# Two-layer mixture-of-experts tower: expert results stored as whole blocks and gathered by GpSimd

**Profile.** One profiled execution on the slowest core, in us unless ns is written; L12 is line 12 of the kernel. 1 busy time (PEld: TensorE's weight loads), 2 busy tenths in 40 slices (PEclk: granted clock), 3 DMA queues, 4 the chain that ended last, 5 costly groups with the idle time before them and its releaser, 6 DMA issues.

```text
span 921.7 us, 20146 instructions
## 1 busy us (share of the span) xinstructions
PE 653.3 (71%) x5788; PEld 486.0 (53%) x5789; DVE 593.2 (64%) x1648; ACT 397.0 (43%) x828; POOL 497.0 (54%) x712
## 2 busy tenths in 40 slices
PE   2989776776504999999944688877888815998700
PEld 2768453443303888888942345554555414887600
DVE  3468699779752777776742668777666443776516
ACT  1345434223511555555532465666555412555500
POOL 6789590166782676764542213544443462777740
PEclk9989998677556999999986698899787756999955
DMA  6599999311414232212124311122220002333234
GB/s 211 150 334 308 301 291 304 132 38 38 143 43 144 57 100 56 55 54 56 43 64 133 115 47 58 64 65 69 69 63 22 27 32 69 97 96 95 65 104 177
DMA packets 63291, 101.09 MB, mean 110 GB/s; under 512 B 10330, under 2 KB 43870, under 8 KB 62464
## 3 DMA queue, kind: packets, MB, share of 16 engines
q1 hardware_dynamic: 50784, 73.40, 26.1%
q0 software_dynamic: 11696, 26.32, 9.0%
q10 hardware_dynamic: 752, 0.66, 0.4%
HBM read 77.19 MB, written 59.31 MB: 148 GB/s over the span
## 4 chain that ended last, share of the span: by engine, by line
PE 51%; DVE 17%; issue 14%; POOL 10%; ACT 3%; DMA 3%; SPq 1%; DVEq 1%; ACTq 0%; POOLq 0%
PE PS L1487 38%; PE PS L1716 8%; POOL region L468 3%; POOL ybuf L656 2%; PE PS L1527 2%; POOL xbuf L619 2%; PE PS L1685 2%; DVE early L1401 2%; DVE work L1160 2%; DVE h L1310 2%; DMA ybuf<-work 1%; DVE work L1150 1%; DVE work L1153 1%; DVE work L1157 1%; ACT xn L835 1%
## 5 line engine op out<-in xcount | busy, mean ns | idle before, releaser
L656 POOL DMA_INDIRECT ybuf<-work x160 | 172.5, 1078 | 113.8 <-ACT work L882 70.3
L619 POOL DMA_INDIRECT xbuf<-xrow,pos x128 | 136.7, 1068 | 143.0 <-DVE pos L1221 91.5
L1487 PE MATMUL PS<-work,region 128*128 128x256 bf16 (+1 forms) x1472 | 162.3, 340 | 0.0
L869 ACT ACTIVATE work<-PS 128x512 f32<-128x512 f32 x120 | 71.6, 597 | 158.3 <-PE PS L1487 158.3
L1285 DVE TENSOR_TENSOR work<-work,PS 128x512 f32<-128x512 f32 x120 | 82.5, 687 | 70.6 <-PE PS L1487 61.1
L1487 PEld LDWEIGHTS PS<-work,region 128*128 (+1 forms) x1472 | 107.7, 108 | 30.1 <-issue 11.5
L1401 DVE TENSOR_REDUCE early<-PS 128x2 f32<-128x512 f32 x128 | 83.1, 685 | 49.3 <-PE PS L1487 48.2
L1716 PE MATMUL PS<-region,work 128*128 x1440 | 101.0, 221 | 5.5 <-ACT work L882 4.6
L1716 PEld LDWEIGHTS PS<-region,work 128*128 128x128 bf16 x1440 | 88.4, 98 | 12.8 <-issue 8.9
L1290 DVE TENSOR_TENSOR work<-work 128x512 bf16<-128x512 f32 x120 | 87.5, 729 | 1.8 <-ACT work L873 1.7
L1487 PE MATMUL PS<-early 128*128 128x256 f32 x280 | 77.4, 411 | 7.9 <-DVE early L1071 4.5
(11 more groups left out here) (324 smaller groups left out, 1212.6 us busy)
## 6 DMA issues: line engine op xcount, KB each, us to landing
xbuf<-blank SPq DMA_DIRECT2D x2, 16640.0 KB, 95.0
early<-xbuf SPq DMA_DIRECT2D x80, 130.0 KB
region<-ybuf SPq DMA_DIRECT2D x32, 256.0 KB, 4.8
region<-stack_dram SPq DMA_DIRECT2D x90, 64.0 KB, 2.2
region<-w SPq DMA_DIRECT2D x2, 2048.0 KB, 13.9
stack_dram<-HL SPq DMA_DIRECT2D x15, 256.0 KB, 2.1
region<-w POOLq DMA_DIRECT2D x3, 1024.0 KB, 5.6
ybuf<-work POOLq DMA_INDIRECT x160
```

What stands on the lines that cost most here:

```text
L619: pool.indirect_dma_start(flat, bass.IndirectOffsetOnAxis(ap=pos[:, t, k:k + 1], axis=0), xra[:, t, 2 * k:2 * k + SENT], None).then_inc(s_ ...
L656: pool.indirect_dma_start(ybuf, bass.IndirectOffsetOnAxis(ap=dest[:, n, a:a + 1], axis=0), ysb[:, n % 4, a, :], None, bounds_check=2 * CAP ...
L869: act.activation(sg[:, j % 2, :], bank[2 * (j % 2)], ACT.Silu).then_inc(f_sg, 1)
L1487: return pe.matmul(o, lhsT, rhs, start=first, stop=last)
```

**Starting point.**

| what | before |
|---|---|
| median of 3 runs | 921.41 us |
| the profiled execution: its time, its span | 923.52 us, 921.7 us |
| busy: PE, DVE, ACT, POOL | 653.3, 593.2, 397.0, 497.0 us |
| chain that ended last: PE, DVE, issue, POOL | 51%, 17%, 14%, 10% |
| slots of layer 0, 290 to 476 us: PE busy, POOL busy, PE clock | 172.3 us, 114.0 us, 0.99 |
| slots of layer 1, 770 to 860 us: PE busy, POOL busy, PE clock | 82.6 us, 61.3 us, 0.97 |
| 860 to 922 us: PE busy, DVE busy, POOL busy, PE clock | 12.2 us, 26.7 us, 22.4 us, 0.61 |
| SyncE's 40 loads of layer 1: stretch of their issue; waits in it | 91.8 us; 33.3 us in 28 waits |
| scatters of layer 0's chunks 0, 1, 2, 3 start; last of chunk 7 | 178.88, 190.62, 206.47, 222.59; 279.71 us |
| GpSimd between 559.17 and 565.79 us: bias, then idle | 1.26 us, 5.15 us |

**Reference program.**

```python
h = tok_conv(x)                       # embedding rows, 3 taps
h = h + recurrence(layernorm(h))      # complex linear recurrence
h = h + moe(layernorm(h), F=512)      # layer 0
h = h + attention(layernorm(h))       # 8 heads of 16
h = h + moe(layernorm(h), F=256)      # layer 1

def moe(x, F):
    top, idx = top_k(x @ router, 2)
    w = softmax(top)
    return sum(w[k] * ((silu(x @ G[idx[k]]) * (x @ U[idx[k]])) @ D[idx[k]]) for k in (0, 1))
```

**Patch.** Blocks keep their place: a slot's 256 results go as one direct DMA, issued by SyncE, to the same block of `ybuf` that its rows came from in `xbuf`. GpSimd then gathers each chunk's results by the positions that it scattered them to (8 indirect DMAs a chunk, 64 a layer), as soon as the slots are stored that hold rows of the chunks up to this one. For that the slots are put in the order in which the chunks open their blocks, and VectorE counts, per chunk, how many stores of each of four buffers are due. There are 39 slots, not 40; the last ones are spare. The rows have no token numbers any more (512 bytes, not 520). In layer 0 the gathers of chunks 0 to 3 go to the freed `xrow` while the slots run; those of chunks 4 to 7 go where layer 0's weights lay, and so stand after the last slot, in pieces of 4 DMAs between GpSimd's other work of the attention. `xbuf` is shared by both layers; instead of a second `xbuf`, `ybuf` is cleared.

```diff
-SLOTS = 2 * NT * P // SW + E
-ROW = 2 * P + 4
+SLOTS = 2 * NT * P // SW + E - 1
+ROW = 2 * P
...
+                def store(n, slot):
+                    after(sp, f_ye, first + n + 1)
+                    at = sp.value_load(btab[0:1, ds(n, 1)], min_val=0, max_val=E * BL + SPARE - 1)
+                    sp.dma_start(yt[ds(at, 1)].rearrange("q p a f -> (q p) a f"), ysb[:, slot, :, :]
+                                 ).then_inc(f_st[slot], 16)
+
+                def turn(n, slot, more=True):
+                    if more:
+                        after(sp, f_T, first + n + 1)
+                        load(n + 4, slot)
+                    if not isinstance(n, int) or n > 1:
+                        store(n - 2, (slot - 2) % 4)
...
-            def collect(layer, store=False):
-                y = ybuf[0:2 * CAP].rearrange("(k p t) f -> k p t f", k=2, p=P)
-                def fetch(c):
-                    for k in range(2):
-                        sp.dma_start(Y[:, k, c * CH:(c + 1) * CH, :], y[k, :, c * CH:(c + 1) * CH, :]
-                                     ).then_inc(s_res[c % 4], 16)
...
-            def results(layer):
-                t0 = layer * SLOTS
-                if not layer:
-                    pool.wait_ge(s_whi, 2)
-                    pool.wait_ge(s_wlo, 2)
-                    stage(0)
-                    stage(1)
-                for n in range(SLOTS):
-                    if not layer and n < 24:
-                        split_piece(n)
-                    after(pool, f_id, t0 + n + 1)
-                    after(pool, f_ye, t0 + n + 1)
-                    for a in range(2):
-                        pool.indirect_dma_start(ybuf, bass.IndirectOffsetOnAxis(ap=dest[:, n, a:a + 1], axis=0),
-                                                ysb[:, n % 4, a, :], None, bounds_check=2 * CAP - 1, oob_is_err=False
-                                                ).then_inc(f_st[n % 4], 16)
+            def fetch(layer, c, choices=(0, 1)):
+                if c == 0:
+                    pool.wait_ge(s_due, layer + 1)
+                if layer or c < NC // 2:
+                    done = [pool.value_load(due[0:1, layer, 4 * c + j:4 * c + j + 1], min_val=16, max_val=320)
+                            for j in range(4)]
+                    for j in range(4):
+                        pool.wait_ge(f_st[j], done[j])
+                    apart(pool)
+                for k in choices:
+                    for j in range(CH):
+                        t = c * CH + j
+                        y = Y[:, c, k, j, :] if layer or c >= NC // 2 else Y0[:, c, k, j, :]
+                        pool.indirect_dma_start(y, None, ybuf, bass.IndirectOffsetOnAxis(ap=pos[:, t, k:k + 1], axis=0)
+                                                ).then_inc(s_gath[c], 16)
...
-            results(0)
+            pool.wait_ge(s_whi, 2)
+            pool.wait_ge(s_wlo, 2)
+            stage(0)
+            stage(1)
+            for n in range(24):
+                split_piece(n)
+            pool.wait_ge(s_scat, 32 * NT)
+            for c in range(NC // 2):
+                fetch(0, c)
...
+            later_y = [(c, k) for c in range(NC // 2, NC) for k in range(2)]
...
             for i in range(NC):
+                for c, k in later_y[:3] if i == 0 else later_y[3:6] if i == 1 else later_y[4 + i:5 + i]:
+                    fetch(0, c, (k,))
                 if i > 1:
                     dispatch(1, i - 2, (0,))
                 if i > 0:
...
-            results(1)
+            for c in range(NC):
+                fetch(1, c)
...
+            def opened_blocks(r, i):          # DVE, after places() of each chunk
+                q = i % 2
+                after(dve, s_qp, r + 1)
+                if i == 0:
+                    link(dve.memset(opened[:, 1, :], 0.0))
+                link(dve.tensor_tensor(opened[:, q, :].rearrange("p (e j) -> p e j", e=E),
+                                       cnt[:, i + 1, :].unsqueeze(2).to_broadcast([P, E, BL]),
+                                       limit.rearrange("p (e j) -> p e j", e=E), ALU.is_gt))
+                link(dve.tensor_tensor(fresh, opened[:, q, :], opened[:, 1 - q, :], ALU.is_gt))
+                start = (0.0 if i == 0 else ends[:, 0, i - 1:i] if i == NC - 1 else rank[:, i - 1, BL * E - 1:BL * E])
+                link(dve.tensor_tensor_scan(rank[:, i, :], ONES, fresh, start, ALU.mult, ALU.add))
...
             def combine(c, i):
-                after(dve, s_g, NC + c + 1)
+                layer = c // NC
+                dve.wait_ge(s_gath[i], 64 + 128 * (layer + 1))
                 for k in range(2):
                     for j in range(CH):
-                        row = h[:, ds(i * CH + j, 1), :].rearrange("p a f -> p (a f)")
-                        last = dve.scalar_tensor_tensor(
-                            row, Y[:, k, ds(i * CH + j, 1), :].rearrange("p a f -> p (a f)"),
-                            wts[:, k, ds(i * CH + j, 1)], row, ALU.mult, ALU.add)
+                        y = Y[:, i, k, j, :] if layer or i >= NC // 2 else Y0[:, i, k, j, :]
+                        row = h[:, i * CH + j, :]
+                        last = dve.scalar_tensor_tensor(row, y, wts[:, k, i * CH + j:i * CH + j + 1], row, ALU.mult,
+                                                        ALU.add)
                     last.then_inc(s_comb, 1)
                     after(dve, s_comb, 2 * c + k + 1)
...
             ffn_dve(1)
-            with dve.Fori(0, NC) as i:
+            for i in range(NC):
                 combine(NC + i, i)
                 dve.sem_inc(s_fin, 1)
```

More of the change, by code:

```diff
@@ L153, in build @@
         posf = later(2 * CH, F32, "p (t k) -> p t k", k=2)
[L154 to L164, removed]
+        rank = later(NC * BL * E, F32, "p (c n) -> p c n", c=NC)
+        opened = later(2 * BL * E, F32, "p (q n) -> p q n", q=2)
+        fresh = later(BL * E)
+        cnt = sb("cnt", [P, NC + 1, E])
+        spot = sb("spot", [P, 8])
+        ends = sb("ends", [P, 2, NC])
+        passed = sb("passed", [1, NC, 40])
+        stores = sb("stores", [1, NC * 4])
+        due = sb("due", [1, 2, NC * 4], I32)
         mk = sb("mk", [P, CH, E], BF16)
@@ L202, in build @@
         ysb = part(at_ + 4608, 1024, ("p (s a n) -> p s a n", dict(s=4, a=2)))
-        dest = part(at_ + 5632, 2 * SLOTS, ("p (n a) -> p n a", dict(a=2)), I32)
-        xbufs = [nc.dram_tensor(f"xbuf{layer}", [E * CAP, ROW], BF16).ap() for layer in range(2)]
-        ybuf = nc.dram_tensor("ybuf", [2 * CAP, P], F32).ap()
+        xbuf = nc.dram_tensor("xbuf", [E * CAP + SPARE * SW, ROW], BF16).ap()
+        ybuf = nc.dram_tensor("ybuf", [E * CAP + SPARE * SW, P], F32).ap()
         wv_sb = later(P)
@@ L273, in build @@
             "s_state", "s_w2", "s_d21", "s_e21", "s_mk", "s_cnt", "s_pos"))
-        s_zero = [sem("s_zero0"), sem("s_zero1")]
-        s_scat = [sem(f"s_scat{k}") for k in range(3)]
+        s_zero = [sem("s_zerox"), sem("s_zeroy")]
+        s_scat = sem("s_scat")
         s_stg = [sem("s_stg0"), sem("s_stg1")]
@@ L394, in ffn_sync @@
                     load(j, j)
-                with sp.Fori(0, SLOTS // 4 - 1) as b:
+                for j in range(4):
+                    turn(j, j)
+                with sp.Fori(1, SLOTS // 4 - 1) as b:
                     for j in range(4):
-                        after(sp, f_T, first + 4 * b + j + 1)
-                        after(sp, f_id, first + 4 * b + j + 1)
-                        load(4 * b + 4 + j, j)
+                        turn(4 * b + j, j)
+                for n in range(4 * (SLOTS // 4) - 4, SLOTS + 2):
+                    turn(n, n % 4, n + 4 < SLOTS)
                 for j in range(4):
-                    sp.wait_ge(f_st[j], 8 * (first + SLOTS))
+                    sp.wait_ge(f_st[j], 160 * layer + 16 * ((SLOTS + 3 - j) // 4))
+                sp.sem_inc(f_st[3], 16)
+                sp.sem_inc(f_x[3], 16)
             def stack(i):
@@ L448, in _ @@
             ffn_sync(0)
-            collect(0)
-            for i in range(1, NC):
+            for i in range(NC):
                 stack(i)
             ffn_sync(1)
-            collect(1, store=True)
-            finish(NC - 1)
+            for c in range(NC):
+                finish(c)
             sp.wait_ge(s_out, 16 * NC)
@@ L611, in dispatch @@
                 r = layer * NC + c
-                t0 = c * CH
                 after(pool, s_lo, r + 1)
                 after(pool, s_pos, r + 1)
-                flat = xbufs[layer].rearrange("r (w e) -> (r w) e", e=2)
                 for k in choices:
[L618 to L622, removed]
+                    for t in range(c * CH, (c + 1) * CH):
+                        pool.indirect_dma_start(xbuf, bass.IndirectOffsetOnAxis(ap=pos[:, t, k:k + 1], axis=0),
+                                                xrb[:, t, :], None).then_inc(s_scat, 16)
             def stage(m):
@@ L889, in ffn_act @@
                         step(b, j)
-                for j in range(3):
```

(73 more changed lines are left out.)

155 lines of the change are left out of this document (59 added, 96 removed).

**Estimate beforehand.** It took GpSimd's scatters, slower than TensorE, to bound layer 1's slots and end. Sum: 921.4 - 27 (layer 1) - 12 (layer 0) + 9 (costs) = 891 us, 8 times in 10 between 880 and 906.

**Effect.** The kernel now needs 3.3% less time.

| | before | after |
|---|---|---|
| median of 4 runs each (lowest to highest) | 921.71 us (920.23 to 922.87) | 892.33 us (888.30 to 893.31) |
| ratio, 95% interval | | 0.967 (0.964 to 0.971) |
| the profiled execution: its time, its span | 923.52, 921.7 us | 892.71, 890.9 us |

A forecast was written before the change was run, and what follows sets the result against it.

The forecast's parts named there:

- GpSimd's scatters pile up in layer 1: Layer 1's slots: two scatters cost GpSimd 2.57 us a slot against TensorE's 2.44; removing them wins 26 to 28 us.
- 39 slots at TensorE's pace: Layer 1: at 9.75 us for four slots, counted from 800.6, VectorE's last slot work comes near 869.
- 64 gathers cost about 82 us beside the slots: Layer 1: at 1.28 us each, starting after some eight slots near 798, gathers end at about 880 to 888.
- The additions need 2.31 us a chunk plus the gaps: Layer 1's end: additions take 20 us in all, ending near 890 to 893, with the output near 895.
- Behind layer 0's slots 8 us are won: Layer 0: the first addition's wait from 472.5 to 481.6 goes, as chunk 0 is already gathered; 8 us won.
- one slot fewer gives 4: Layer 0's slots: one slot fewer wins another 4 us.
- Block counting and late gathers: Layer 0's early scatters and the attention: VectorE's counting plus 12 gathers before one normalisation cost about 8 to 10 us.
- The strongest way to lose: SyncE, issuing a load and store per slot, sets the pace: well over 4 us a pair, about 930 us; slower 0.04.

**Why the prediction was right, and where it was not.**

The main cause of the measured outcome is that collecting the expert results no longer follows the slots but runs beside them. With layer 1's gathers held back until every slot was stored, and all else as changed, the kernel took 965.46 us instead of 892.33, even more than the 921.71 of before. The number of GpSimd's transfers does not do it, their place does: in the changed kernel they start 33.6 us into the slots. That the order of the slots by chunk is what allows this follows from the code; another order was not run. Layer 0's share of the gain is read from the two traces; no run took it back alone.

Point by point, with stretches of the two profiled executions (spans 921.7 and 890.9 us):

- *GpSimd's scatters pile up in layer 1; scatters, fetch and additions behind the slots are 26 to 28 us to be won.* The mechanism held. From ScalarE's last result to the first addition there were 14.3 us; now the first addition starts 1.8 us ahead of it. From the first addition to the end it is 22.7 us instead of 27.3. That is 16.1 + 4.6 = 20.7 us, and with 2.4 us from the slots themselves 23.1 in all: about 4 less than forecast.

- *39 slots at TensorE's pace put VectorE's last slot work near 869.* This is the step that failed, although the trace shows 868.2: that is luck. The forecast counted from the slots' start in the kernel before (769.4 us), so it meant 99.6 us of slots; measured were 106.5 us from a start at 761.7. An earlier start hid a slower pace. (The slot at 800.6 us from which it counted is the fourteenth by TensorE's transposes, and not the ninth; only so does its 869 follow.) Four slots took about 11.0 us instead of 9.75. So the slots gained nothing from the scatters' leaving: with them, 40 slots had taken 104.8 us to VectorE's last work, at 10.8 us for four in their second half, where ScalarE waited for buffers. SyncE's queue issues the load of a later slot behind a store that waits for ScalarE; result, store, load and landing follow one another before TensorE can transpose. With the store issued one turn later, and nothing else, the slots took 99.65 us and the kernel 887.18. With the block numbers that SyncE needs for its addresses read ahead besides, four slots took 9.67 us, the slots 96.0 and the kernel 883.89. With the numbers read ahead alone there was no gain: 110.6 and 894.51 us. So the order of the queue came first and SyncE's instructions second; together they kept back 10.5 us of the slots, of which 8.4 arrived in the whole time.

- *64 gathers cost about 82 us beside the slots and end by 880 to 888.* The price held, and the end at 884.1 is luck again. Most took 0.94 us and 0.30 between, 1.30 each on average, 83 us in all; two gaps of 4.0 and 2.2 us come on top, the first a wait for a store. But counted from the slots' start the forecast had the first gather at 28.6 us and the end at 110.6 to 118.6; measured were 33.6 and 122.4. The first gather does wait for about eight stores, and these came later at the slower pace. Beside the slots the gathers cost little: with layer 1's gathers held back, VectorE's work in the slots ended after 105.5 us instead of 106.6. They end together with the additions, which is why faster slots give back only part of what they save: with both changes to SyncE's queue the last additions wait 4.45 us for gathers.

- *The additions need 2.31 us a chunk plus the gaps, 20 us in all.* Right: they ran from 868.2 to 888.3 us. It is a gain of its own. In the kernel before, with only the loop over the chunks written out, a chunk took 2.46 us instead of 3.18 and the kernel 916.21 us instead of 921.90.

- *Behind layer 0's slots 8 us are won, one slot fewer gives 4.* 13.4 us instead of 12, in the trace: 4.7 us in the slots themselves and 8.7 behind them. The 8.63 us that the first addition had waited are gone, since chunk 0's last gather had been issued 120 us earlier.

- *Block counting and late gathers cost 8 to 10 us.* 5.8 us between the two profiles, so this term was too large. (Other profiles make the part in the attention smaller still: from layer 0's first addition to layer 1's first copy, two with the attention of before took 287.7 and 288.6 us, five with the changed one 290.4 to 293.4.) The counting is real: about 1.06 us of VectorE's time per chunk, and the starts of layer 0's scatters of chunks 1, 2 and 3 drew 2.7 us further apart. But the slots of layer 0 began at 290.1 instead of 290.0 us, because the first scatter came 2.2 us earlier; why is not shown, and six profiles whose code is the same up to there differ by up to 5.7 us at this point. The 12 late gathers delayed the normalisation behind them by 2.9 us, not by their 15, since most of them fell into time in which GpSimd would have waited for VectorE anyway. The rest of the 5.7 us in the attention is not taken apart: with the gathers spread out the first delay fell to 0.5 us, but by the next to last of the normalisations it had grown back to 5.6, against 6.1 in the changed kernel.

So the sum of 891 us came out at 892.33 because mis-sizings cancel: 4 us too much gain in layer 1 stand against 3 us too much cost and 1.4 us too little gain in layer 0. That the time agrees so closely is luck: the stretch to the first slot alone differs by up to 5.7 us from profile to profile.

- *The strongest way to lose: SyncE becomes the pacemaker, at well over 4 us a pair of load and store, 930 us.* SyncE did become the pacemaker in layer 1, but at about 11.0 / 4 = 2.75 us a pair, 0.3 over TensorE's 2.44. The forecast had the number in hand: 1.5 us of SyncE for each of the 40 loads alone makes about 2.9 a pair, more than 2.44. But it asked only for the case of well over 4 us, and let the sum run at TensorE's pace.

**What to carry to other kernels.**

Work that collects results can be hidden beside the work that makes them if each consumer waits for its own producers; where every consumer waits for all of them, it stands at the end in full (965.46 us here). The producers should then be ordered so that the first consumer's are done early; that part is argued from the code and was not varied here. When a transfer is moved to an in-order queue, look at what stands behind it there: a store that waits for a result delays every load behind it. Here, issuing it one turn later took 6.9 us off the slots and lost nothing in the whole time. An absolute time that agrees is no proof of a step: compare the length of each stretch from its own start.

**What the runs showed of the hardware.**

- A load from SyncE whose address comes from a table costs it more than the issue: in the chain of the changed kernel reading the block's number takes 0.39 to 0.47 us and 0.15 behind it, and the issue 0.35, and with the steps between them one transfer of the loop follows the other at about 1.25 us. Ten numbers read in one go took 2.26 to 2.42 us, 0.23 to 0.24 each. The Trainium skill ("Runtime: NRT & Kernel Launch", section "Instruction fetch mechanics") gives about 200 ns for each register in bulk loads; it speaks of loads from HBM, and the measured 0.23 to 0.24 us, from a table on the chip, is near it.
- Where the chain of waits runs through a 128 KB load in layer 1's slots, it mostly landed 1.9 to 2.4 us after its issue (2.72 and 2.97 in two cases early in the slots). The Trainium skill ("DMA: Bandwidth & Descriptors", section "Anatomy of one DMA — SWDGE (gpsimd) path") puts the fixed part of a transfer that GpSimd issues at about 2.0 us, most of it the receipt of the last write. With its term for the bytes 128 KB would come to 2.0 + 0.3 = 2.3 us, an estimate from that page. These loads, which SyncE issues, mostly took that or a little less. In the chain of the changed kernel the landing is 2.07 of the 4.55 us between a result and the arrival of the next rows.
- An indirect DMA of 128 rows takes GpSimd nearly the same whether it scatters or gathers: mostly 0.98 us and 0.30 between for the scatters of the kernel before, 0.94 and 0.30 for the gathers.
- On VectorE, a loop over chunks with computed addresses costs 0.7 us a chunk over the same additions written out (3.18 against 2.46 us).
